# A fused two-layer transformer kernel: attention B takes its sets batch by batch, with set 0's first scores inside the last projection tiles and four output tiles inside the last rounds

## Chip, cores and metric

One NeuronCore of a Trainium2 chip runs the whole program. The metric is the device time of one execution in microseconds (us), median of several runs.

## What is computed

The input is x of shape (2, 512, 512): 1024 rows of 512, in eight tiles of 128 rows, four tiles a batch. Four layers follow one another, each added to x:

```
x = x + attention_a(layernorm(x), 4-bit codes and scales for q, k, v, o)   # 32 heads of 128, 8 kv heads
x = x + experts(layernorm(x), gate_w, lora_A, lora_B)                      # 8 experts, top 2, rank 64
x = x + attention_b(layernorm(x), Wq, Wk, Wv, Wo)                          # 32 heads of 16, 8 kv heads
x = x + experts(layernorm(x), gate_w, lora_A, lora_B)
```

Attention B, where the change lies:

```python
q, k = rope(x @ Wq), rope(x @ Wk); v = x @ Wv       # kv head j serves query heads 4j .. 4j+3
att = einsum(q, k) / sqrt(16), causal
probs = softmax(att)
out = einsum(probs, v) @ Wo
```

## The kernel before, in words

Each engine has its own program, written out by hand, and the engines meet at semaphores; no scheduler moves anything. TensorE (PE) does the matmuls into eight PSUM banks, VectorE (DVE) and ScalarE (ACT) empty them, GpSimd (POOL) works on SBUF alone. Numbers that need more than fp16 are kept as a high and a low half, and a product is three matmuls (`three`, L997 to L999).

Attention B has three stages.

**Projections**, a loop over the tiles t = 0 to 7. PE multiplies tile t with Wq (`wide` in pieces, `bq_ps`) and with Wk and Wv (`bkv_ps`), and between the pieces turns the rotated q and k of the tiles before (`stack_t`, L1277): six units of four blocks a tile, units 0 to 3 of q, 4 and 5 of k. DVE makes the rotation products (`rope_products`, L1876, L1877), POOL adds them (L660, L662) and takes the low half (L666, L671), ACT writes the high half (`stack_high`, L946 and L950) and copies v (`bv_done`). The turned units are copied to `qt_b` and `kt_b` by ACT (L962, `bt_act`) and, units 2 and 3 of tiles 0 to 5, by DVE (L1885, `bt_dve`). The units of tiles 6 and 7 use two banks in turn (`t_bank`: 4 and 7) and only ACT empties them. The normalized tiles are turned through banks 3 and 4 (`LN_BANK[2]`).

**Rounds.** There are 16 sets, each one kv head j and one batch b (`j, b = q // 2, q % 2`: both batches of a head, then the next head). For a set PE first makes the scores with queries on partitions, step by step (`b_scores(q, c, i)`: c is one of two pairs of heads, i the query tile; i = 2 also does i = 0), L1322 with the mask L1307. DVE takes the maxima (`b_max`, L1924 to L1927), POOL splits them in five steps into three bf16 terms (`b_split`, L687 to L695), PE turns them (`b_turn_max`, L1334), DVE copies them (`b_max_out`, L1934). PE then makes the scores again with keys on partitions, less the turned maxima (`b_keys(q, step)`, L1341, L1346, L1307), ACT takes the exps (`b_exps`, L768, L772), and PE multiplies with v (`b_pv(q, kt)`, L1408). ACT copies the result (`b_ctx_out`, L778), PE turns it back (`b_ctx_turn`, L1418) and DVE divides by the sums (`b_ctx`, L1909, L1911, `bctx`). `B_STEPS` is the table of the steps of scores and turned maxima; a step's place in it gives its two banks, 0 and 1 or 2 and 3 in turn, and the count of `bs_read` that it waits for: the step two places before must have been read. Round q has the keys of set q, scores of sets q + 1 and q + 2 and `b_pv` of set q - 1. Ahead of round 0 stands a prologue with all scores of set 0 and most of set 1.

**Output.** For the eight tiles: `turn` (L1202) turns a tile of `ctx_b` (m = NT + t, banks 2 and 0), `m_high` (ACT, L908) and `m_low` (DVE, L1815) write its halves, `second` multiplies with Wo into bank 6 or 7, DVE adds to x (`y_add`, L1821) and takes the statistics of the next layer norm (`ln_stats`, L1492 to L1496). Tiles 0 and 1 are turned in round 16 and tile 0 is multiplied at the end of that round; the other seven follow after round 17, then the experts.

The waits that matter here, as PE has them:

```python
                if at >= 2:
                    pe.wait_ge(bs_read, at - 1)          # b_scores
...
                    if t >= NT - 2:
                        held = (t, w - 2) if w >= 2 else (t - 1, w + 4)
                        pe.wait_ge(bt_act, act_units(*held))      # stack_t
...
                pe.wait_ge(mt_done, m + 1)               # second
```

## Time and profile before

| | |
|---|---|
| runs | 1033.1, 1034.91, 1030.29 us; median 1033.1 |
| profiled execution | 1035.46 us, its span 1033.7 us |
| mean granted clock of TensorE | 0.975 |
| busy | PE 966.7, DVE 794.8, ACT 614.7, POOL 591.2 us |
| attention B | from about 752 us of the span to about 980 us |

A page of the profile gives busy times and shares; the timeline gives single instructions with their start, their length and, in brackets, how long the engine stood idle before and what released it. PE's matmuls are pipelined: the distance between two starts, not the length of one, is what a matmul costs. Times below are us from the start of the span.

### The profile page before, as it was taken

What the parts mean: (1) busy time and instruction counts of PE and PEld (TensorE: products, weight loads), DVE (VectorE), ACT (ScalarE), POOL (GpSimd) and SP (SyncE); (2) the same over time, 40 slices, a digit from 0 to 9 for tenths busy, and PEclk for the clock granted to TensorE, in tenths of its full rate; (3) what the DMA queues carried; (4) which work ended last, traced back from release to release, by engine and by line L of the source; (5) the groups of instructions that cost most, each with busy time, mean ns of one, the idle gap of its engine ahead of it and who ended that gap; (6) DMA issues with size and microseconds to landing.
All of it is one profiled execution on the core that took longest, in us unless ns stands there. A gap on an engine that the chain in (4) does not pass through costs nothing.

```text
span 1033.7 us, 21645 instructions
## 1 busy us (share of the span) xinstructions
PE 966.7 (94%) x7747; PEld 534.9 (52%) x7747; DVE 794.8 (77%) x1856; ACT 614.7 (59%) x1350; POOL 591.2 (57%) x579
## 2 busy tenths in 40 slices
PE   3688999999999999999999999878999799998998
PEld 1244555555555555455555555435466455554554
DVE  5867887887887887887887888857786788883744
ACT  2266666676675765766666665543547588887131
POOL 3767976967867867868768776132778211110111
PEclk9888999999999999999999999989999799999999
DMA  8154575374464474574573572610000000000002
GB/s 288 51 174 127 108 180 132 88 198 122 79 195 117 90 199 114 95 199 95 114 199 82 127 160 70 160 26 1 1 2 2 2 3 3 3 2 2 1 2 82
DMA packets 179895, 95.48 MB, mean 92 GB/s; under 512 B 168032, under 2 KB 168544, under 8 KB 175200
## 3 DMA queue, kind: packets, MB, share of 16 engines
q1 hardware_dynamic: 170016, 49.64, 22.0%
q10 hardware_dynamic: 9792, 44.59, 13.3%
q8 instruction: 66, 1.08, 0.4%
q14 instruction: 21, 0.17, 0.1%
HBM read 50.17 MB, written 2.10 MB: 51 GB/s over the span
## 4 chain that ended last, share of the span: by engine, by line
PE 77%; DVE 8%; issue 5%; POOL 5%; ACT 4%; DMA 1%; SPq 0%; ACTq 0%; DVEq 0%; POOLq 0%
PE bank L997 15%; PE bank L998 15%; PE bank L999 15%; PE bank L1408 4%; PE bank L1084 3%; PE bank L1086 3%; PE bank L1085 3%; PE bank L1104 3%; PE bank L1105 3%; PE bank L1106 3%; PE bank L1341 2%; PE bank L1322 2%; PE bank L1346 2%; PE bank L1307 1%; DVE bank L1610 1%
## 5 line engine op out<-in xcount | busy, mean ns | idle before, releaser
L519 POOL TENSOR_TENSOR rt<-rt 128x512 f32<-128x512 f32 x80 | 100.9, 1266 | 140.6 <-DVE rt L1595 140.6
L1627 DVE SCALAR_TENSOR_TENSOR bw_hi<-bank,rden,bw_hi 128x128 f16<-128x128 f32 (+3 forms) x256 | 123.3, 544 | 61.2 <-ACT bw_hi L787 61.2
L756 ACT ACTIVATE bank<-bank,shift,c_score 128x128 f32<-128x128 f32 (+3 forms) x256 | 147.2, 604 | 2.1
L1610 DVE CUSTOM_DVE_ANT_0 bank<-bank,mask_w 128x512 f32<-128x512 f32 (+3 forms) x256 | 118.0, 518 | 21.8 <-PE bank L1086 21.5
L787 ACT ACTIVATE bw_hi<-bank,rden 128x128 f16<-128x128 f32 (+3 forms) x256 | 114.3, 535 | 25.7 <-DVE rden L1620 25.6
L751 ACT ACTIVATE shift<-smax,c_score 128x4 f32<-128x4 f32 x64 | 19.0, 297 | 163.5 <-DVE smax L1610 163.5
L997 PE MATMUL bank<-xt,wq_hi 128*128 128x512 f16 x256 | 98.9, 386 | 2.2 <-DVE rt L1595 1.8
L998 PE MATMUL bank<-xt,wq_hi 128*128 128x512 f16 x256 | 98.6, 385 | 0.0
L999 PE MATMUL bank<-xt,wq_lo 128*128 128x512 f16 x256 | 98.5, 385 | 0.0
L997 PE MATMUL bank<-wo_hi,arena 128*128 128x512 f16 x256 | 97.5, 381 | 0.6 <-DVE x L1639 0.6
L998 PE MATMUL bank<-wo_lo,arena 128*128 128x512 f16 x256 | 97.5, 381 | 0.0
L999 PE MATMUL bank<-wo_hi,arena 128*128 128x512 f16 x256 | 97.4, 380 | 0.0
L768 ACT ACTIVATE pt<-bank,c_score_b 128x512 f32<-128x512 f32 x128 | 81.0, 686 | 26.9 <-PE bank L1307 26.9
L526 POOL TENSOR_TENSOR arena<-rt,arena 128x512 f16<-128x512 f32 x80 | 92.1, 1156 | 6.5 <-ACT arena L740 5.7
L1084 PE MATMUL bank<-arena 128*128 128x512 f16 (+3 forms) x256 | 74.6, 304 | 16.4 <-DVE bw_hi L1627 8.4
L1104 PE MATMUL bank<-bw_lo,arena 128*128 128x512 f16 (+3 forms) x256 | 77.2, 302 | 7.4 <-DMA bw_lo<-bw_hi 7.0
L1085 PE MATMUL bank<-arena 128*128 128x512 f16 (+3 forms) x256 | 77.9, 304 | 0.0
L1105 PE MATMUL bank<-bw_lo,arena 128*128 128x512 f16 (+3 forms) x256 | 77.3, 302 | 0.0
L1086 PE MATMUL bank<-arena 128*128 128x512 f16 (+3 forms) x256 | 75.1, 305 | 0.0
L1927 DVE TENSOR_REDUCE smax_b<-bank 128x2 f32<-128x1024 f32 (+1 forms) x64 | 58.8, 954 | 20.2 <-PE bank L1307 20.1
L1106 PE MATMUL bank<-bw_lo,arena 128*128 128x512 f16 (+3 forms) x256 | 74.0, 302 | 0.0
L1593 DVE TENSOR_TENSOR rt<-bank,sin_a 64x512 f32<-64x512 f32 x80 | 55.5, 693 | 23.0 <-PE bank L999 21.1
(233 smaller groups left out, 2618.0 us busy)
## 6 DMA issues: line engine op xcount, KB each, us to landing
qcode<-in_q_codes ACTq DMA_DIRECT2D x8, 1024.0 KB, 5.0
qscale<-in_q_scales ACTq DMA_DIRECT2D x8, 1024.0 KB, 8.1
ocode<-in_o_codes ACTq DMA_DIRECT2D x7, 1024.0 KB, 4.9
oscale<-in_o_scales ACTq DMA_DIRECT2D x7, 1024.0 KB, 8.4
kvcode<-in_k_codes ACTq DMA_DIRECT2D x8, 256.0 KB, 8.7
kvcode<-in_v_codes ACTq DMA_DIRECT2D x8, 256.0 KB, 9.0
kvscale<-in_k_scales ACTq DMA_DIRECT2D x8, 256.0 KB, 9.0
kvscale<-in_v_scales ACTq DMA_DIRECT2D x8, 256.0 KB, 9.3
```

Of the source, the lines that this page charges most:

```text
L756: act.activation(a_rows(i, s), a_rows(i, s), ACT.Exp, bias=shift[:, s % 2, c:c + 1], scale=c_score[:, 0:1], accum_out=bank[3][:, SUMS_AT + ...
L787: act.activation(p_row[:, s % 2, HI_AT[i]:HI_AT[i] + P_STEP * i + 1:P_STEP], turned_back(i, s), ACT.Copy, scale=rden[:, s % 2, c:c + 1]).t ...
L997: pe.matmul(out_ap, a_hi, b_hi, start=(k == 0), stop=False)
L998: pe.matmul(out_ap, a_hi, b_lo, start=False, stop=False)
L999: return pe.matmul(out_ap, a_lo, b_hi, start=False, stop=(stop and k == n - 1))
L1084: pe.matmul(o_ap, q_hi[:, s, qs], k_hi[:, b, 0:w], start=True, stop=False)
L1085: pe.matmul(o_ap, q_hi[:, s, qs], k_lo[:, b, 0:w], start=False, stop=False)
L1086: mm = pe.matmul(o_ap, q_lo[:, s, qs], k_hi[:, b, 0:w], start=False, stop=True)
L1104: pe.matmul(o_ap, v_hi[:, b, vs], hi, start=(kt == 0), stop=False)
L1105: pe.matmul(o_ap, v_hi[:, b, vs], lo, start=False, stop=False)
L1610: dve.tensor_tensor_reduce(bank[bk][:, o:o + (i + 1) * P], bank[bk][:, o:o + (i + 1) * P], mask_w[:, S - (i + 1) * P:S], 1.0, LOWEST, ALU. ...
L1627: dve.scalar_tensor_tensor(out=p_row[:, s % 2, LO_AT[i]:LO_AT[i] + P_STEP * i + 1:P_STEP], in0=turned_back(i, s), scalar=rden[:, s % 2, c: ...
```

## The change

The sets are taken batch by batch (`set_place`: j = q % 8, b = q // 8), so that sets 0 to 7 need only tiles 0 to 3. Three steps of set 0's scores stand in projection tiles 6 and 7 on PE, and so do their maxima on DVE; these three steps use banks 3 and 4 (`EARLY`, `step_bank`), each waiting for the one before, and the units of tiles 6 and 7 use bank 5 for bank 4. The prologue is put in another order. Output tiles 0 and 1 are turned in round 15 and multiplied there, tile 2 is turned in round 15 and multiplied in 16, tile 3 is turned in 16 and multiplied in 17. Their results go to banks 1 and 3 (`y_bank`), and DVE writes both halves of them (`m_both`), adds and takes the statistics (`out_add`) within its rounds. Tiles 4 to 7 stay behind the rounds.

```diff
-B_STEPS = [(0, 0, 3), (0, 0, 2), (0, 0, 1), (0, 1, 3), (0, 1, 2), (0, 1, 1), (1, 0, 2), (0, "max", 0), (1, 0, 3),
+B_STEPS = [(0, 0, 3), (0, 0, 2), (0, 0, 1), (0, 1, 3), (0, 1, 2), (0, 1, 1), (1, 0, 2), (1, 0, 3), (0, "max", 0),
            (1, 0, 1), (1, 1, 3)]
...
+EARLY = 3
...
+def set_place(q):
+
+    return q % KV_HEADS, q // KV_HEADS
+
+
+def step_bank(at):
+
+    return 3 if at < EARLY else 2 * (at % 2)
+
+
+def y_bank(m):
+
+    return (1, 3)[m % 2] if NT <= m < NT + ST else 6 + m % 2
...
-    return ((2, 7) if t < NT - 2 else (4, 7))[unit % 2]
+    return ((2, 7) if t < NT - 2 else (5, 7))[unit % 2]
...
-                if q == SETS:
-                    m_high(NT, 1.0)
-                    m_high(NT + 1, 1.0)
...
-            for t in range(2, NT):
+            for t in range(ST, NT):
                 m_high(NT + t, 1.0)
...
+                    if (t, w) == (NT - 2, 0):
+                        pe.wait_ge(bv_done, NT - 1)
...
-                j, b = q // 2, q % 2
+                j, b = set_place(q)
                 at = STEP_AT[q, c, i]
-                if at >= 2:
-                    pe.wait_ge(bs_read, at - 1)
+                if at:
+                    pe.wait_ge(bs_read, at if at <= EARLY else at - 1)
...
+                if t == NT - 2:
+                    pe.wait_ge(xt_done, NT * 3)
+                    pe.wait_ge(bt_act, act_units(ST - 1, UNITS - 1))
+                    pe.wait_ge(bt_dve, dve_units(ST - 1, 3))
+                    b_scores(0, 0, 3)
+                if t == NT - 1:
+                    b_scores(0, 0, 1)
...
+                if t == NT - 2:
+                    b_scores(0, 0, 2)
             stack_t(NT - 2, (2, 3))
             pe.wait_ge(bt_act, act_units(NT - 3, UNITS - 1))
-            pe.wait_ge(bt_dve, dve_units(ST - 1, 3))
+            b_scores(0, 1, 3)
+            stack_t(NT - 2, (4, 5))
             pe.wait_ge(bq_mul, NT)
-            b_scores(0, 0, 3)
-            b_scores(0, 0, 2)
-            b_scores(0, 0, 1)
-            stack_t(NT - 2, (4, 5))
-            b_scores(0, 1, 3)
+            b_scores(0, 1, 2)
+            b_scores(0, 1, 1)
             stack_t(NT - 1, (0, 1))
...
-                if q == SETS:
-                    turn(NT, ctx_b[:, 0], bctx, 2 * KV_HEADS - 1)
-                    turn(NT + 1, ctx_b[:, 1], bctx, 2 * KV_HEADS - 1)
+                if q == SETS - 1:
+                    turn(NT, ctx_b[:, 0], bctx, KV_HEADS)
+                    turn(NT + 1, ctx_b[:, 1], bctx, KV_HEADS)
+                if q == SETS + 1:
+                    second(NT + 3, "b_o")
...
+                if q == SETS - 1:
+                    second(NT, "b_o")
...
+                if q == SETS - 1:
+                    turn(NT + 2, ctx_b[:, 2], bctx, KV_HEADS)
+                    second(NT + 1, "b_o")
                 if q == SETS:
-                    second(NT, "b_o")
-
-            for t in range(1, NT):
+                    turn(NT + 3, ctx_b[:, 3], bctx, KV_HEADS)
+                    second(NT + 2, "b_o")
+
+            turn(NT + ST, ctx_b[:, ST], bctx, SETS)
+            for t in range(ST, NT):
                 if t + 1 < NT:
-                    turn(NT + t + 1, ctx_b[:, t + 1], bctx, 2 * KV_HEADS - (t + 1 < ST))
+                    turn(NT + t + 1, ctx_b[:, t + 1], bctx, SETS)
...
+                if t == NT - 2:
+                    b_max(0, 0, 3)
+                if t == NT - 1:
+                    b_max(0, 0, 1)
+                dve.wait_ge(bq_ps, t + 1)
...
+            def m_both(m):
+
+                dve.wait_ge(mt_ps, m + 1)
+                dve.tensor_copy(mt_hi[:, m % 2], bank[MT_BANK[m % 2]][:]).then_inc(mthi_done, 1)
+                m_low(m, 1.0)
+
+            def out_add(t):
+                y_add(NT + t, t, c_out_b)
+                dve.wait_ge(y_added, NT + t + 1)
+                ln_stats(3, t)
...
+                if q == SETS - 1:
+                    m_both(NT)
+                    m_both(NT + 1)
+                    m_both(NT + 2)
+                    out_add(0)
                 if q == SETS:
-                    m_low(NT, 1.0)
-                    m_low(NT + 1, 1.0)
-            y_adds(NT, 1.0, c_out_b, 3)
+                    out_add(1)
+                    m_both(NT + 3)
+                    out_add(2)
+            out_add(3)
+            m_low(NT + ST, 1.0)
+            y_adds(NT, 1.0, c_out_b, 3, ST)
```

How this moves the instructions, at three places. Line numbers of the changed kernel differ: L1293 is `stack_t` (L1277 before), L1319 the scores (L1322), L1304 the mask (L1307), L1011 to L1013 `three` (L997 to L999), L1331 the turned maxima (L1334).

PE in projection tile 6, of the change: behind the first piece of the product with Wq stand two turned units, and now the scores (0, 0, 3).

```order
L1011 MATMUL bank<-bw_hi,xt 128x512
L1012 MATMUL bank<-bw_lo,xt 128x512
L1013 MATMUL bank<-bw_hi,xt 128x512
L1293 MATMUL bank<-ident_h,q_stack 128x128 x8
L1319 MATMUL bank<-kt_b,qt_b 128x512 x2
L1304 MATMUL bank<-sel 128x64 x4
```

The two rows L1319 and L1304 are new there; before, no scores stood inside the loop over tiles.

PE behind the last projection matmul, before:

```order
L1277 MATMUL bank<-ident_h,q_stack 128x128 x16
L1322 MATMUL bank<-kt_b,qt_b 128x512 x2
L1307 MATMUL bank<-sel 128x64 x4
L1322 MATMUL bank<-kt_b,qt_b 128x384 x2
L1307 MATMUL bank<-sel 128x64 x4
L1322 MATMUL bank<-kt_b,qt_b 128x128 x2
L1307 MATMUL bank<-sel 128x64 x4
L1322 MATMUL bank<-kt_b,qt_b 128x256 x2
L1307 MATMUL bank<-sel 128x64 x4
L1277 MATMUL bank<-ident_h,k_stack 128x128 x8
```

and now:

```order
L1293 MATMUL bank<-ident_h,q_stack 128x128 x16
L1319 MATMUL bank<-kt_b,qt_b 128x512 x2
L1304 MATMUL bank<-sel 128x64 x4
L1293 MATMUL bank<-ident_h,k_stack 128x128 x8
L1319 MATMUL bank<-kt_b,qt_b 128x384 x2
L1304 MATMUL bank<-sel 128x64 x4
L1319 MATMUL bank<-kt_b,qt_b 128x128 x2
L1304 MATMUL bank<-sel 128x64 x4
L1319 MATMUL bank<-kt_b,qt_b 128x256 x2
L1304 MATMUL bank<-sel 128x64 x4
```

Three steps of scores stood ahead of the units of k of tile 6 before; now one step does, and two come behind them.

DVE behind the last sets, before, from `b_ctx(14)` on:

```order
L1911 TENSOR_TENSOR ctx_b<-bank,rden_b 128x4x64
L1815 SCALAR_TENSOR_TENSOR mt_lo<-bank,mt_hi 128x512 x2
L1909 RECIPROCAL rden_b<-bank 128x16
L1911 TENSOR_TENSOR ctx_b<-bank,rden_b 128x4x64
L1821 SCALAR_TENSOR_TENSOR x<-bank,c_out_b,x 128x512
```

and now, from `out_add(2)` on:

```order
L1852 SCALAR_TENSOR_TENSOR x<-bank,c_out_b,x 128x512
L1523 BN_STATS bn<-x 128x6
L1525 BN_AGGR mv<-bn 128x2
L1527 TENSOR_SCALAR mv<-mv 128x1
L1925 RECIPROCAL rden_b<-bank 128x16
L1927 TENSOR_TENSOR ctx_b<-bank,rden_b 128x4x64
L1852 SCALAR_TENSOR_TENSOR x<-bank,c_out_b,x 128x512
L1523 BN_STATS bn<-x 128x6
L1525 BN_AGGR mv<-bn 128x2
L1527 TENSOR_SCALAR mv<-mv 128x1
L1846 SCALAR_TENSOR_TENSOR mt_lo<-bank,mt_hi 128x512 x2
```

The sums of tiles 2 and 3 (L1852) with their statistics now stand ahead of and behind `b_ctx(15)` (L1925, L1927), and the low halves of tiles 4 and 5 (L1846) stand behind both.

## Rows read from the trace of the kernel before

**Rows 1.** The page, busy us (share of the span) and instructions of TensorE.
```profile
PE 966.7 (94%) x7747; PEld 534.9 (52%) x7747; DVE 794.8 (77%) x1856; ACT 614.7 (59%) x1350; POOL 591.2 (57%) x579
```

**Rows 2.** Timeline of PE: start us, us, engine, line, operation, count [idle before].
```profile
826.48 1.06 PE L1408 MATMUL bank<-pt,bv 128*32 128x512 f32 x8
...
927.19 1.06 PE L1408 MATMUL bank<-pt,bv 128*32 128x512 f32 x8
```

**Rows 3.** Timeline of PE in the head.
```profile
798.40 0.61 PE L1277 MATMUL bank<-ident_h,q_stack 128*128 128x128 f16 x8
...
800.30 0.39 PE L1322 MATMUL bank<-kt_b,qt_b 64*128 64x512 f16 x2
...
800.58 0.33 PE L1322 MATMUL bank<-kt_b,qt_b 64*128 64x384 f16 x2
...
809.55 0.38 PE L1334 MATMUL bank<-ident_b,m_stack 128*128 128x128 bf16 x4 [1.44 <-DVE smax_b L1925]
...
810.72 0.61 PE L1346 MATMUL bank<-m_turned,sel 64*128 64x512 bf16 x2 [0.19 <-DVE m_turned L1934]
...
823.33 0.50 PE L1322 MATMUL bank<-kt_b,qt_b 64*128 64x384 f16 x2
```

**Rows 4.** Windows of PE in the head: stretch, us, busy, granted clock, DMA share, GB/s.
```profile
810.00:811.00 1.00, 0.81 (x10) 0.82 0.00 0
...
824.00:825.00 1.00, 1.00 (x26) 0.85 0.08 25
```

**Rows 5.** Timeline of ACT in the head.
```profile
800.16 1.06 ACT L946 ACTIVATE q_stack<-rq 128x1024 f16<-128x1024 f32 x1 [0.25 <-POOL rq L660]
...
801.80 1.07 ACT L962 ACTIVATE qt_b<-bank 128x512 f16<-128x512 f32 x2
...
806.46 1.08 ACT L962 ACTIVATE kt_b<-bank 128x512 f16<-128x512 f32 x2
```

**Rows 6.** Timeline of DVE in the head.
```profile
797.29 0.76 DVE L1876 TENSOR_TENSOR rq<-bank,sin_b 128x256 f32<-128x256 f32 x2 [1.58 <-PE bank L999]
...
800.79 1.23 DVE L1927 TENSOR_REDUCE smax_b<-bank 128x2 f32<-128x1024 f32 x1 [1.63 <-PE bank L1307]
801.93 0.95 DVE L1924 TENSOR_REDUCE smax_b<-bank 128x2 f32<-128x768 f32 x1
...
803.12 1.86 DVE L1927 TENSOR_REDUCE smax_b<-bank 128x2 f32<-128x512 f32 x2
```

**Rows 7.** Timeline of POOL in the head, first of five splits.
```profile
807.93 0.23 POOL L687 TENSOR_TENSOR m_stack<-smax_b,one 128x16 bf16<-128x16 f32 x1 [3.38 <-DVE smax_b L1927]
```

**Rows 8.** Timeline of PE in the tail.
```profile
942.69 0.34 PE L1341 MATMUL bank<-qt_b,kt_b 64*128 64x384 f16 x2 [0.41 <-ACT pt L768]
...
949.31 0.66 PE L1418 MATMUL bank<-ident,ctx_t 128*128 128x128 f32 x4 [0.92 <-ACT ctx_t L778]
950.77 1.97 PE L1202 MATMUL bank<-ident,ctx_b 128*128 128x128 f32 x8 [0.81 <-DVE ctx_b L1911]
952.67 3.00 PE L1408 MATMUL bank<-pt,bv 128*32 128x512 f32 x32
955.60 0.39 PE L997 MATMUL bank<-bw_hi,mt_hi 128*128 128x512 f16 x1
...
958.20 0.60 PE L1418 MATMUL bank<-ident,ctx_t 128*128 128x128 f32 x4
```

**Rows 9.** Windows of PE in the tail.
```profile
950.00:951.00 1.00, 0.23 (x1) 0.80 0.00 0
...
954.00:955.00 1.00, 1.00 (x16) 1.00 0.00 0
```

**Rows 10.** Timeline of DVE behind the rounds.
```profile
964.89 0.75 DVE L1821 SCALAR_TENSOR_TENSOR x<-bank,c_out_b,x 128x512 f32<-128x512 f32 x1 [0.54 <-PE bank L999]
...
966.69 0.68 DVE L1815 SCALAR_TENSOR_TENSOR mt_lo<-bank,mt_hi 128x512 f16<-128x512 f32 x1
967.92 0.75 DVE L1821 SCALAR_TENSOR_TENSOR x<-bank,c_out_b,x 128x512 f32<-128x512 f32 x1 [0.54 <-PE bank L999]
```

More of the change, by code:

```diff
@@ L1213, in second @@
                     ks = slice(k * P, (k + 1) * P)
-                    mm = three(bank[6 + m % 2][:], mt_hi[:, m % 2, ks], mt_lo[:, m % 2, ks], wh[:, k], wl[:, k], k, KT)
+                    mm = three(bank[y_bank(m)][:], mt_hi[:, m % 2, ks], mt_lo[:, m % 2, ks], wh[:, k], wl[:, k], k, KT)
                 mm.then_inc(y_ps, 1)
@@ L1386, in _ @@
-            b_scores(0, 1, 1)
+            b_scores(0, 1, 2)
+            b_scores(0, 1, 1)
+            stack_t(NT - 1, (0, 1))
+            b_scores(1, 0, 2)
+            stack_t(NT - 1, (2, 3))
+            b_scores(1, 0, 3)
+            stack_t(NT - 1, (4, 5))
+            b_turn_max(0)
+            pe.wait_ge(bv_done, NT)
+            b_keys(0, 0)
             pe.wait_ge(bt_act, act_units(NT - 1, UNITS - 1))
             pe.wait_ge(bt_dve, dve_units(NT - 3, 3))
-            pe.wait_ge(bv_done, NT)
@@ L1390, in _ @@
-            b_scores(1, 0, 2)
-            b_turn_max(0)
-            b_scores(1, 0, 3)
-            b_keys(0, 0)
             b_scores(1, 0, 1)
@@ L1397, in b_pv @@
             def b_pv(quad, kt):
-                j, b = quad // 2, quad % 2
+                j, b = set_place(quad)
                 if kt == 0:
@@ L1820, in y_add, with y_adds @@
                 dve.wait_ge(y_ps, m + 1)
-                dve.scalar_tensor_tensor(out=x[:, t], in0=bank[6 + m % 2][:], scalar=factor[:, 0:1], in1=x[:, t],
+                dve.scalar_tensor_tensor(out=x[:, t], in0=bank[y_bank(m)][:], scalar=factor[:, 0:1], in1=x[:, t],
                                          op0=ALU.mult, op1=ALU.add).then_inc(y_added, 1)
-            def y_adds(m0, scale, factor, after):
-                for t in range(NT):
-                    if t + 1 < NT and (t or m0 != NT):
+            def y_adds(m0, scale, factor, after, t0=0):
+                for t in range(t0, NT):
+                    if t + 1 < NT:
                         m_low(m0 + t + 1, scale)
@@ L1886, in stack_out @@
                                     bank[t_bank(t, w)][:].rearrange("p (c n) -> p c n", c=4)).then_inc(bt_dve, 1)
[L1888 to L1901 removed]
             def b_ctx(quad):
[L1906 removed]
+                j, b = set_place(quad)
                 ps = bank[CTX_BANK][:].rearrange("p (t h d) -> p t h d", t=ST, h=GROUP)
@@ L1918, in b_max @@
                 at = STEP_AT[q, c, i]
-                two = banks[:, 2 * (at % 2):2 * (at % 2) + 2]
+                two = banks[:, step_bank(at):step_bank(at) + 2]
                 dve.wait_ge(bs_ps, at + 1)
```

83 lines of the change are left out of this document (39 added, 44 removed).

## The prediction

> **What bounds the kernel now.** I read the page first: TensorE (PE) is busy for 94% of the span [rows 1], so only time in which PE waits, or runs at its lower clock, can be won; the change adds and removes no matmul. Next the chain of waits and PE's timeline, at the two ends of attention B. In between, the rounds are full: the first `b_pv` of a round comes at 826.48 in round 1 and at 927.19 in round 13, twelve rounds of 8.39 us with no wait of PE [rows 2]. Nothing in these rounds changes but the order of the sets (first batch first), which costs nothing: each set has the same matmuls, and PE covers them.
>
> The head is the stretch from the last projection matmul (798.40) to the first score of round 1 (823.33), 24.9 us [rows 3]. What can be won in it is waits, the longest 1.44 us ahead of `b_turn_max(0)` at 809.55 [rows 3], and a clock at half: in 810 to 811 the granted clock was 0.82, so it fell near 810.6, and it was 0.85 in 824 to 825, so it rose near 824.3 [rows 4]: 13.7 us at 1.2 GHz. Who is late there? ScalarE (ACT) copies q_stack and k_stack of tile 7 from 800.16 and then turned units until 807.5 [rows 5]; all twelve units of tiles 6 and 7 pass through two banks that ACT alone empties, some 0.55 us each. VectorE (DVE) has 14 reductions of scores, 1.14 us for i=3, 1.19 for i=2 by their starts [rows 6].
>
> The tail is the last three rounds. Waits of 0.41, 0.92 and 0.81 us stand there, and the eight transposes of tiles 0 and 1 took 1.90 us to the next start [rows 8]; the clock is at half in that stretch [rows 9], so at full clock it would be 0.95.
>
> **Part 1, scores of set 0 inside projection tiles 6 and 7.** Their matmuls last 0.28 us (i=3, 800.30 to 800.58 [rows 3]), 0.34 (i=2, by the columns) and 0.17 (i=1): 0.79 us later end of the projections. Their reductions, 1.14 + 1.19 + 0.6 = 2.9 us, move into DVE's idle time of these tiles: it waited 1.58 us for PE before the rotation products of tile 7 [rows 6], and the tile before alike. I walk through it. The i=3 reduction ends before tile 6's products are due. The i=2 reduction starts after k's products, near 794.2, ends near 795.4, and PE wants it read (all three steps use banks 3 and 4) at 795.3: 0.1 us. So tile 7's last matmul, the products and ACT's copies of q_stack come 0.87 us later.
>
> **Part 2, what follows in the head.** ACT's copy of unit 2 of tile 6, at 801.80 [rows 5], comes at 802.7. PE has only units 2 and 3 and `b_scores(0, 1, 3)` until then, and unit 4 needs that copy: **PE idles from about 801.5 to 803.4, 1.9 us**. Behind that wait stand `b_scores(0, 1, 2)` and (0, 1, 1). Going on with 0.55 us an ACT copy, 0.2 us from PE to a reader, and the reductions' prices: (0, 1, 1) is read at 806.45, POOL's five splits take 1.6 us (807.93 to the matmul at 809.55 [rows 3, 7]), `b_turn_max(0)` runs at 808.15 (before 809.55), and DVE copies it after (1, 0, 3), at 808.8. The first shifted maximum is then at 809.5 where it was at 810.72 [rows 3]: 1.2 us earlier, at full clock. From there DVE's reductions of sets 1 and 2 (four of them before `b_scores(2, 0, 3)`) lead until 813.6, and after them the scores, `b_keys` and ACT's exps take turns; at full clock round 1 would begin at 819.2, **4.1 us** earlier than 823.33. At half clock from 803.5 on I get 810.85 for the maximum and 823.2 for round 1, since each PE step doubles: **0.1 us** earlier. These are the bounds. No run shows the clock of the new order. I take 1.5 us, nearer to the lower one: the trace lost its clock after a wait of 1.44 us among matmuls as thin as these [rows 3, 4], and the new order has a longer one, earlier; but in the stretch where `b_turn_max(0)` stood alone PE now has more to do, so that part of the low clock should come back.
>
> The Trainium skill (TensorE: Matmul & The Clock Gate, A second HAM failure mode: psum-queue depth-cycling) says that a kernel which cycles PSUM banks, with short idle times of PE between groups of matmuls, moves back and forth between the two clocks and pays for it. This trace agrees in the head, where the clock fell behind short waits [rows 4]. By that rule alone the head would give the lower bound, and the sum would be 0.7 us.
>
> **Part 3, banks.** Units of tiles 6 and 7 use bank 5 for bank 4. The wait that it adds, `bv_done` of tile 6, is for a copy that ACT makes ahead of the units of that tile, so it is over when PE comes there. Nothing.
>
> **Part 4, the tail.** Eight transposes and the output tiles 0 and 1 (twelve matmuls a tile, 2.6 us by 955.60 to 958.20 [rows 8]) move into round 15, tile 2 into 16, tile 3 into 17. Round 15 then is PE-bound, its waits for ACT's exps (0.41 and some 0.2 of smaller ones) are filled, and so is the 0.92 for `ctx_t`. The copy of the high halves moves from ACT to DVE, at some 0.68 us like that of `mt_lo` [rows 10]. What DVE has queued is now late twice. First: from `turn(NT + 2)` DVE has the two halves of tile 2 (about 2.0 us to their end), the sum of tile 0 with its statistics (1.80 us from 964.89 to 966.69 [rows 10]), and then `b_ctx(14)`. PE needs 0.44 + 2.6 for the transposes and `second(NT + 1)`; from the start of `b_ctx_turn` to the matmul that waited for `bctx` it was 1.46 us (949.31 to 950.77 [rows 8]), so `bctx` comes at 4.5, hardly held up by a DVE that is free at 3.8, and `b_pv(15, 0)` waits **1.0 us** for it. Second: the first halves of tile 4 can be split only when `b_ctx(15)` is done, and its `m_low` stands behind `out_add(3)`, which needs `second(NT + 3)`: 0.2 + 1.80 + 0.68 = 2.7 us, beside which PE has just two groups of four transposes, 0.9. PE waits **1.8 us**. So 2.8 us of waits stand against 0.41 + 0.92 + 0.81 = 2.14 and 0.2 of waits, and 0.95 of low clock, 3.3 in all [rows 8]; with 0.1 more of low clock in the first `b_pv` behind them it is 3.4: **0.6 us** faster. From there each output tile takes 3.03 us as before (964.89 to 967.92 [rows 10]), and the experts follow unchanged. If the clock stays up it is 0.6; if it falls in the 1.8 us wait, a stretch like the 3.4 us from 950.6 to 954.0 [rows 9] costs half of it, 1.7: bounds 0.6 faster and 1.1 slower.
>
> **Sum.** 1.5 + 0.6 = 2.1 us. The profiled execution took 1035.46 us with a span of 1033.7, and 2.1 less is 1033.4. It is 2.4 above the median of the runs, 1033.1; the median goes to **1031.0**. The runs of before lie between 1030.29 and 1034.91; I take 0.5%, 5.2 us, as what this measurement can tell from no change.
>
> **Rivals.**
> *The clock stays at 2.4 GHz through the head.* For it: the early scores thicken PE's work in tiles 6 and 7, and the wait of 1.44 us is gone. Against it: the new wait at 801.5. It gives 4.1 + 0.3 (round 1 itself ran 0.3 us over 8.39) + 0.6 = 5.0 us, 1028.1.
> *ACT's queue gates the head.* Its copies begin 0.87 us later and everything behind waits as before; the low clock lasts as long as now. The head gives 0.1, the tail 0.6: 1032.4. In effect the early scores then do nothing for the time.
> *The clock, on the slower side.* It falls at 803.5 for 810.6 and comes back 3.4 us later (as long as the tail's low stretch), so round 1 starts 0.4 us later and 3.4 us of round 1 at half speed cost 1.7; and it falls in the wait ahead of `second(NT + 4)`, 1.1 slower. Together 3.2: 1036.3. It decides if PE's low stretches together exceed the 17.1 us of now (13.7 and 3.4) by more than some 3 us. For it: both new waits (1.9 and 1.8) are longer than any PE wait in these stretches now. Against it: at half speed the same thin matmuls fill more of PE's time, and the clock should return as it did at 824.3.
> *The set order* could change rounds 2 to 13 if it made a buffer late; rows 2 show no slack on PE there, but no wait either, and no dependency is nearer than before. I give it nothing.
>
> **How the numbers follow.** Forecast 0.47, clock up 0.15, ACT's queue 0.22, slower clock 0.16. The range, 1027.8 to 1035.3, takes in the first three with some 1 us of scatter, and more than half of the last. Faster by over 0.5% (under 1027.9) is half of the second case and a small part of the forecast, 0.11; slower by over 0.5% (over 1038.3) is a sixth of the last, 0.03; the rest, 0.86, is within.
>
> **What would show it.** Right, in order: the last projection transposes near 799.3; a PE wait of about 1.9 us for ACT near 801.5; the first `m_turned` matmul between 809.5 and 810.9; round 1 between 821 and 822.5; `b_pv(15, 0)` after a wait of 1.0 us for DVE; 1.8 us ahead of `second(NT + 4)`; 3.03 us a tile after it. Wrong: a clock at 1.0 throughout 803 to 825, a wait in tiles 6 or 7 above 0.3 us, or rounds other than 8.39.

## The result, and the profile after

The changed kernel takes 1029.7 us (median of 20 runs, 1028.2 to 1033.8) where the kernel before takes 1033.2 (20 runs, 1029.7 to 1034.9): 0.997 of its time, interval 0.9961 to 0.998, so 2.1 to 4.0 us faster. That lies within 0.5%, and in the range; the forecast was 2.1 us, it is 3.4 by the medians.

The profiled execution took 1030.97 us with a span of 1029.2. The page's row of TensorE, to be held against [rows 1]:

```profile
PE 961.0 (93%) x7747; PEld 532.6 (52%) x7747; DVE 796.9 (77%) x1860; ACT 612.3 (59%) x1346; POOL 591.1 (57%) x579
```

The same matmuls are busy for 5.7 us less. No matmul went away, so they ran less at half clock. Where? The timeline of PE through the last projection tiles and the head, as in [rows 3]:

```profile
785.37 0.60 PE L1021 MATMUL bank<-ident,xn 128*128 128x128 f32 x4
...
789.01 0.39 PE L1319 MATMUL bank<-kt_b,qt_b 64*128 64x512 f16 x2
...
793.64 0.34 PE L1319 MATMUL bank<-kt_b,qt_b 64*128 64x384 f16 x2
...
795.54 0.28 PE L1319 MATMUL bank<-kt_b,qt_b 64*128 64x256 f16 x2 [0.19 <-DVE smax_b L1941]
...
799.52 0.61 PE L1293 MATMUL bank<-ident_h,q_stack 128*128 128x128 f16 x8
800.60 0.89 PE L1293 MATMUL bank<-ident_h,q_stack 128*128 128x128 f16 x8 [0.47 <-ACT qt_b L979]
801.42 0.39 PE L1319 MATMUL bank<-kt_b,qt_b 64*128 64x512 f16 x2
...
803.51 1.00 PE L1293 MATMUL bank<-ident_h,k_stack 128*128 128x128 f16 x8 [1.65 <-ACT qt_b L979]
...
810.45 0.39 PE L1343 MATMUL bank<-m_turned,sel 64*128 64x512 bf16 x2 [0.67 <-DVE m_turned L1950]
...
820.24 0.34 PE L1319 MATMUL bank<-kt_b,qt_b 64*128 64x384 f16 x2 [0.25 <-DVE smax_b L1943]
...
823.07 1.06 PE L1430 MATMUL bank<-pt,bv 128*32 128x512 f32 x8
```

The three early steps stand at 789.01, 793.64 and 795.54, and the last of them waits 0.19 us for a reduction. The projections end at 799.52, and the wait that the new order adds is there, 1.65 us for ACT's copy of a turned unit. The first shifted maximum comes at 810.45, round 1 at 820.24 where it came at 823.33 [rows 3]. DVE takes the early reductions in what was idle time:

```profile
789.84 1.22 DVE L1943 TENSOR_REDUCE smax_b<-bank 128x2 f32<-128x1024 f32 x1
...
794.19 0.96 DVE L1940 TENSOR_REDUCE smax_b<-bank 128x2 f32<-128x768 f32 x1 [0.34 <-PE bank L1304]
...
798.42 0.75 DVE L1907 TENSOR_TENSOR rq<-bank,sin_b 128x256 f32<-128x256 f32 x2 [1.14 <-PE bank L1013]
```

It still waits 1.14 us for PE before the products of tile 7, where it waited 1.58 [rows 6]. Windows of PE (stretch, us, busy, granted clock, DMA share, GB/s) show the clock:

```profile
802.00:803.00 1.00, 0.00 (x0) 1.00 0.00 0
803.00:804.00 1.00, 0.49 (x6) 0.82 0.00 0
...
806.00:807.00 1.00, 0.90 (x10) 0.50 0.00 0
807.00:808.00 1.00, 1.00 (x22) 0.98 0.00 0
...
812.00:813.00 1.00, 0.38 (x14) 1.00 0.00 0
...
962.00:963.00 1.00, 0.00 (x0) 1.00 0.00 0
```

It falls near 803.6, behind the wait of 1.65 us, and is back near 807.0: 3.4 us at 1.2 GHz in place of 13.7 [rows 4]. It then stays up: the granted clock is 1.00 in the stretch from 812, where PE is busy for 0.38. In the tail, for [rows 8]:

```profile
938.69 1.04 PE L1216 MATMUL bank<-ident,ctx_b 128*128 128x128 f32 x8
...
952.50 2.36 PE L1430 MATMUL bank<-pt,bv 128*32 128x512 f32 x32 [0.90 <-DVE ctx_b L1927]
954.79 0.66 PE L1216 MATMUL bank<-ident,ctx_b 128*128 128x128 f32 x4
...
963.64 0.39 PE L1011 MATMUL bank<-bw_hi,mt_hi 128*128 128x512 f16 x1 [1.70 <-DVE mt_lo L1846]
...
966.68 0.38 PE L1011 MATMUL bank<-bw_hi,mt_hi 128*128 128x512 f16 x1
```

The two waits forecast for DVE's queue are there, 0.90 and 1.70 us. The 32 `b_pv` matmuls of set 15 take 2.29 us from start to start (952.50 to 954.79), where they took 2.93 (952.67 to 955.60 [rows 8]), and a tile then takes 3.04. What the 1.70 us waits for stands on DVE:

```profile
961.10 0.75 DVE L1852 SCALAR_TENSOR_TENSOR x<-bank,c_out_b,x 128x512 f32<-128x512 f32 x1 [0.52 <-PE bank L1013]
961.89 0.69 DVE L1523 BATCH_NORM_STATS2 bn<-x 128x6 f32<-128x512 f32 x1
...
962.90 1.28 DVE L1846 SCALAR_TENSOR_TENSOR mt_lo<-bank,mt_hi 128x512 f16<-128x512 f32 x2
```

The low half of tile 4 stands behind the sum of tile 3 and its statistics, 1.80 us. The rounds are unchanged: twelve of them take 8.39 us each as before, and PE's time from the first `b_pv` to the last turned maxima is 113.57 us, 113.58 before.

### The profile page after: what moved, and what is told of

It reads as the page before. It is cut to its first block, busy times and chain, and to the rows that moved or that the text cites. A ratio compares the mean times of both kernels' runs of the same rounds, so it can differ in the third digit from the quotient of the medians.

```text
span 1029.2 us, 21646 instructions
## 1 busy us (share of the span) xinstructions
PE 961.0 (93%) x7747; PEld 532.6 (52%) x7747; DVE 796.9 (77%) x1860; ACT 612.3 (59%) x1346; POOL 591.1 (57%) x579
## 3 DMA queue, kind: packets, MB, share of 16 engines
q8 instruction: 66, 1.08, 0.4%
## 4 chain that ended last, share of the span: by engine, by line
PE 76%; DVE 9%; POOL 5%; issue 5%; ACT 4%; DMA 1%; SPq 0%; ACTq 0%; DVEq 0%; POOLq 0%
PE bank L1011 15%; PE bank L1012 15%; PE bank L1013 15%; PE bank L1430 4%; PE bank L1098 3%; PE bank L1100 3%; PE bank L1099 3%; PE bank L1118 3%; PE bank L1120 3%; PE bank L1119 3%; PE bank L1338 2%; PE bank L1319 2%; PE bank L1343 2%; PE bank L1304 1%; DVE bank L1641 1%
## 5 line engine op out<-in xcount | busy, mean ns | idle before, releaser
L1011 PE MATMUL bank<-xt,wq_hi 128*128 128x512 f16 x256 | 98.8, 386 | 2.2 <-DVE rt L1626 1.8
L1013 PE MATMUL bank<-xt,wq_lo 128*128 128x512 f16 x256 | 98.4, 384 | 0.0
L1011 PE MATMUL bank<-wo_hi,arena 128*128 128x512 f16 x256 | 97.5, 381 | 0.6 <-DVE x L1670 0.6
L1013 PE MATMUL bank<-wo_hi,arena 128*128 128x512 f16 x256 | 97.3, 380 | 0.0
```

What stands on the lines that cost most here:

```text
L1011: pe.matmul(out_ap, a_hi, b_hi, start=(k == 0), stop=False)
L1013: return pe.matmul(out_ap, a_lo, b_hi, start=False, stop=(stop and k == n - 1))
```

## The experiments

What comes ahead of attention B varies by up to 4 us between executions of any of these kernels, so executions are compared by stretches of PE's timeline, each between instructions that all the kernels have: **A** from the last layer-norm transposes (785.37 here; 785.66 before) to the first shifted maximum, **B** from there to the first `b_pv`, the **tail** from the last turned maxima (936.64 here; 940.06 before) to the first gate matmul of the experts (975.76; 980.26). "Low" is the time at 1.2 GHz within A and B. A, B, the tail and "low" are read from the one profiled execution of each kernel; the medians and ratios are of all its runs, each ratio against runs of the kernel before that were taken with it.

| kernel | A | B | A + B | low, and where | tail | median us (runs) | ratio to before, interval |
|---|---|---|---|---|---|---|---|
| before | 25.06 | 15.76 | 40.82 | 13.7 (810 to 824) | 40.20 | 1033.2 (20) | |
| the change | 25.08 | 12.62 | 37.70 | 3.4 (803 to 807) | 39.12 | 1029.7 (20) | 0.997, 0.9961 to 0.998 |
| e1 | 25.35 | 13.22 | 38.57 | 3.4 (807 to 811) | 39.11 | 1031.6 (12) | 0.9991, 0.9976 to 1.0007 |
| e2 | 24.40 | 14.52 | 38.92 | 6.8 (812 to 819) | 37.66 | 1029.1 (12) | 0.9959, 0.9944 to 0.9974 |
| e3 | 25.11 | 14.95 | 40.06 | 10.2 (807 to 821, in two) | 37.67 | 1030.7 (12) | 0.9978, 0.9963 to 0.9993 |
| e4 | 25.05 | 15.12 | 40.17 | 13.6 (802 to 822, in two) | 39.12 | 1030.9 (12) | 0.998, 0.9964 to 0.9995 |
| e5 | 24.40 | 14.33 | 38.73 | 6.8 (812 to 819) | 39.13 | 1031.1 (12) | 0.9976, 0.9964 to 0.9988 |
| e6 | 25.08 | 13.99 | 39.07 | 3.4 (816 to 819) | 40.32 | 1030.4 (7) | 0.9969, 0.9956 to 0.9981 |
| e7 | 23.60 | 14.64 | 38.24 | 10.2 (800 to 817, in two) | 39.12 | 1029.9 (10) | 0.9964, 0.9949 to 0.9978 |
| e8 | 24.93 | 12.61 | 37.54 | 3.4 (801 to 805) | 37.59 | 1028.6 (6) | 0.9954, 0.9939 to 0.9969 |
| e9 | 23.62 | 14.65 | 38.27 | 10.2 (801 to 818, in two) | 37.59 | 1028.0 (6) | 0.9948, 0.9931 to 0.9964 |
| e10 | 23.62 | 14.66 | 38.28 | 10.2 (801 to 818, in two) | 37.66 | 1028.1 (6) | 0.9945, 0.9926 to 0.9964 |
| e11 | 24.41 | 12.61 | 37.02 | none | 39.11 | 1029.4 (6) | 0.9962, 0.9947 to 0.9977 |
| e12 | 22.92 | 12.95 | 35.87 | none | 37.58 | 1028.5 (5) | 0.994, 0.9926 to 0.9953 |

The stretches of one execution hold to 0.1 us where nothing differs (the tail is 39.11 to 39.13 in six kernels); the intervals of the ratios are some 3 us wide. So the stretches tell the steps apart and the ratios tell only the larger sums. Two kernels are called not separated where the intervals of their ratios overlap.

### Taking the change apart

**e1**: the new tail and set order, with the head of before (scores, banks and prologue).

```diff
-EARLY = 3
+EARLY = 0
...
+            pe.wait_ge(bt_dve, dve_units(ST - 1, 3))
+            pe.wait_ge(bq_mul, NT)
+            b_scores(0, 0, 3)
+            b_scores(0, 0, 2)
+            b_scores(0, 0, 1)
+            stack_t(NT - 2, (4, 5))
             b_scores(0, 1, 3)
-            stack_t(NT - 2, (4, 5))
-            pe.wait_ge(bq_mul, NT)
+            stack_t(NT - 1, (0, 1))
...
```

> The tail of the change with the head of before (sets by batch; no early scores; the prologue and banks of before). If the tail gives what the two traces show between the first keys of the last set and the first matmul of second(NT + 4), it is 1.1 us faster than before (27.2 us there before, 26.2 in the change). If the whole 3.4 us come from the head, no change. If the clock falls in the 1.7 us wait ahead of second(NT + 4), it is 0.6 us slower.

The tail is 39.11, 1.1 shorter than before, as expected; by the ratio e1 isn't separated from the kernel before. The head, with PE's instructions in the order of before (on the sets of the new order), took 38.57 where it took 40.82. The clock was low for 3.4 us there and not for 13.7:

```profile
807.00:808.00 1.00, 0.15 (x2) 0.93 0.00 0
...
811.00:812.00 1.00, 0.67 (x18) 0.86 0.00 0
```

The waits ahead of the first turned maxima are those of before, up to the 1.44 us (1.45 here). So the same head differs by 2.2 us from one execution to another, and what differs is its clock.

**e2**: the new head and set order, with the output tiles where they were.

```diff
-                if q == SETS - 1:
-                    turn(NT, ctx_b[:, 0], bctx, KV_HEADS)
-                    turn(NT + 1, ctx_b[:, 1], bctx, KV_HEADS)
+                if q == SETS:
+                    turn(NT, ctx_b[:, 0], bctx, KV_HEADS)
+                    turn(NT + 1, ctx_b[:, 1], bctx, KV_HEADS)
...
-                if q == SETS - 1:
-                    second(NT, "b_o")
...
+                if q == SETS:
+                    second(NT, "b_o")
...
```

> The head of the change with the tail of before. Theory: the head gives the larger part, 2.3 to 2.8 us faster than before, with the low clock in the head cut from some 13.7 us to some 3.4 us in most executions. Rival: the head gives the 0.1 us of the bound at half clock, and the tail all the rest.

The tail is 37.66, shorter than the change's by 1.46 us: without the moved output tiles it is better. The gain, 0.9959 or some 4 us, is more than the 2.3 to 2.8 us expected, since the shorter tail is in it; the low clock of the head was cut to 6.8 us and not to 3.4.

**e3**: the kernel before with the set order alone.

```diff
-                j, b = q // 2, q % 2
+                j, b = set_place(q)
...
                 if q == SETS:
-                    turn(NT, ctx_b[:, 0], bctx, 2 * KV_HEADS - 1)
-                    turn(NT + 1, ctx_b[:, 1], bctx, 2 * KV_HEADS - 1)
+                    turn(NT, ctx_b[:, 0], bctx, KV_HEADS)
+                    turn(NT + 1, ctx_b[:, 1], bctx, KV_HEADS)
...
```

> Before, with the sets taken batch by batch and nothing else. Theory: 0 us, within 0.3; the rounds are of 8.39 us as before. Rival: if the order of the sets itself saves a wait of set 1 for the copies of tile 7, up to 0.5 us faster.

My theory, that the order gives nothing, fell: 0.9978 (0.9963 to 0.9993), and a tail of 37.67, 2.5 us less than before. PE's timeline of e3 in the tail:

```profile
946.46 0.66 PE L1423 MATMUL bank<-ident,ctx_t 128*128 128x128 f32 x4 [0.92 <-ACT ctx_t L783]
946.96 1.04 PE L1207 MATMUL bank<-ident,ctx_b 128*128 128x128 f32 x8
947.92 2.36 PE L1413 MATMUL bank<-pt,bv 128*32 128x512 f32 x32
950.22 0.39 PE L1002 MATMUL bank<-bw_hi,mt_hi 128*128 128x512 f16 x1
```

From the transposes of `ctx_t` to the first output tile it is 3.76 us here and 6.29 before (949.31 to 955.60 [rows 8]). The wait of 0.92 is still there; the 0.81 is gone, since a batch-first order has finished batch 0 after set 7 and `turn(NT)` no longer waits for the division of set 14 next to it. With it went the low clock: the eight transposes take 0.96 and not 1.90, the 32 `b_pv` 2.30 and not 2.93. That is 0.81 + 0.94 + 0.63 = 2.4 of the 2.5. Both executions with the tail and the set order of before (before and e6, below) lost the clock there, for 3.4 us; none of the others did.

**e4**: the change without the early scores; their three steps stand behind the last projection tile, in the new prologue.

```diff
-EARLY = 3
+EARLY = 0
...
-                if t == NT - 2:
-                    b_scores(0, 0, 3)
-                if t == NT - 1:
-                    b_scores(0, 0, 1)
...
+            pe.wait_ge(bt_dve, dve_units(ST - 1, 3))
+            pe.wait_ge(bq_mul, NT)
+            b_scores(0, 0, 3)
+            b_scores(0, 0, 2)
+            b_scores(0, 0, 1)
             b_scores(0, 1, 3)
             stack_t(NT - 2, (4, 5))
-            pe.wait_ge(bq_mul, NT)
...
```

> The change without the early scores: set 0's first three steps stand behind the last projection tile again, the prologue is in the new order, the tail is the new one. Theory (the early scores matter, because they take 2.9 us of VectorE's reductions out of the head): the head gives at most half, so 1.0 to 2.0 us slower than the change. Rival (the new prologue's order does it, with the scores of set 1 spread among the turned units): as fast as the change within 0.4 us, since the projections then also end 1.4 us earlier.

A is 25.05 and 25.08 in the change, each with 3.4 us of low clock in it: the early scores do not bring the first shifted maximum nearer. Without them the projections end 1.4 us earlier, and PE then waits for their reductions behind it (0.99 and 0.85 us). B is 2.5 us longer, with 13.6 us of low clock in A and B together for 3.4. By the ratios the two kernels aren't separated (0.998 and 0.997). What the early scores give is thus bound up with where the clock falls, and is not shown.

### The clock

Theory after these four: the instructions moved are worth about 1 us in the head, and the rest is how long the clock is low and where. The rival: the clock only follows the longest wait, and filling that wait gives its low stretch back. The fillers below are matmuls on weights and a tile that lie in memory, into a free bank; nothing uses their results.

**e5**: eight fillers in the change's wait of 1.65 us.

```diff
             b_scores(0, 1, 3)
+            for _ in range(8):
+                pe.matmul(bank[4][:], xt_hi[:, 0, 0:P], bw_hi[:, 0:D], start=True, stop=True)
             stack_t(NT - 2, (4, 5))
```

> The change with eight extra matmuls of 128x512 (1.72 us at full clock, results unused) in the wait of PE for ACT ahead of the units of k of tile 6. If the clock falls there because PE stands idle, it stays at 2.4 GHz from 803 on, the low stretch of 3.4 us in the profile is gone, and the time is equal or up to 0.5 us less, since that stretch is led by ACT and VectorE anyway. If the low clock there costs what PE's doubled steps suggest, 0.8 us or more less. If idle time of PE has nothing to do with it, the clock falls as before and the time is 0.1 us more.

**e6**: seven fillers in the kernel before, in its wait of 1.44 us; no other instruction moves.

```diff
             b_scores(1, 0, 2)
+            for _ in range(7):
+                pe.matmul(bank[5][:], xt_hi[:, 0, 0:P], bw_hi[:, 0:D], start=True, stop=True)
             b_turn_max(0)
```

> The kernel before with seven extra matmuls of 128x512 (1.5 us) in the wait ahead of b_turn_max(0), results unused. Theory: the 13.7 us at 1.2 GHz cost the old head most of what the new one gains: with the clock up, round 1 starts 2.5 to 4 us earlier and the kernel is 2 to 3.5 us faster than before, with not one instruction moved. Rival: the head is led by VectorE's reductions in either case, and the clock is worth under 1 us; then the early scores and the order do the work.

PE's timeline of e6 at that place, and its windows:

```profile
807.22 1.68 PE L1392 MATMUL bank<-bw_hi,xt 128*128 128x512 f16 x7
808.74 0.39 PE L1334 MATMUL bank<-ident_b,m_stack 128*128 128x128 bf16 x4
```

```profile
812.00:813.00 1.00, 0.33 (x14) 1.00 0.00 0
814.00:815.00 1.00, 0.98 (x22) 1.00 0.00 0
816.00:817.00 1.00, 1.00 (x14) 0.50 0.00 0
```

The wait is full, A stays 25.08, and the clock falls at 816 and not at 810: 3.4 us low for 13.7, B 1.8 us shorter. One execution would not be enough for this, since e1 has the same head unfilled and low for 3.4 us too. The runs together are: the ratio is 0.9969 (0.9956 to 0.9981) with no instruction of the kernel moved, so at least 1.9 us, and each run has a mean granted clock, 0.985 on average over the seven of e6 and 0.980 over the 22 of the kernel before beside them. That 0.005 of 1030 us is, as an estimate, some 10 us less at 1.2 GHz, what the two profiles show too.

The same averages for others: 0.982 to 0.983 in e1 and e3 (12 runs each), 0.983 in e4 (12), 0.985 in the change (20), 0.987 in e11 (6). Two things follow. The new head is low for less time than the old one under the same tail: the change against e1 is 0.003, an estimate of some 6 us less at 1.2 GHz, though single runs of either spread over 0.978 to 0.990. And the profiles are single draws: that of before has a mean clock of 0.975, as low as any of its runs, that of e1 has 0.985, near the top of its own. So 13.7 us is probably more than the kernel before usually loses in its head, and 40.82 us more than that head usually takes; the averages are of the whole program and don't show where.

e5 gained nothing (0.9976 against 0.997, not separated): its clock was up at 803 to 807 and low at 812 to 819, A 0.7 shorter, B 1.7 longer. Nor is it shown that the filling did this. e2, with the same head and no filling, has the same A and the same low stretch; its windows:

```profile
803.00:804.00 1.00, 0.64 (x8) 1.00 0.00 0
...
812.00:813.00 1.00, 0.62 (x12) 0.70 0.00 0
814.00:815.00 1.00, 1.00 (x18) 0.50 0.00 0
```

So the wait of 1.65 us can be passed with the clock up (e2, e11) or not (the change, e8), with the same instructions; and the two heads that had kept their clock there, with nothing added behind the maxima (e2, e5), lost it at 812. For this head the rival falls. What each costs can be read off: 3.4 us low at 803 to 807 cost 0.7 us (A 25.08 for 24.40), and 6.8 us at 812 to 819 cost 1.7 to 1.9 (B 14.33 and 14.52 for 12.62). Where PE alone led it would be half of the low time, 1.7 and 3.4 (an estimate: at half clock each distance doubles, as 0.96 to 1.90 above). Here PE shares the lead with ACT. The exps of e2 start so on ACT:

```profile
815.15 1.26 ACT L785 ACTIVATE pt<-bank,c_score_b 128x512 f32<-128x512 f32 x2 [3.80 <-PE bank L1307]
817.08 1.26 ACT L785 ACTIVATE pt<-bank,c_score_b 128x512 f32<-128x512 f32 x2 [0.66 <-PE bank L1307]
819.11 1.26 ACT L785 ACTIVATE pt<-bank,c_score_b 128x512 f32<-128x512 f32 x2 [0.77 <-PE bank L1307]
```

and in the change, at full clock:

```profile
815.23 1.27 ACT L785 ACTIVATE pt<-bank,c_score_b 128x512 f32<-128x512 f32 x2 [3.02 <-PE bank L1304]
816.68 1.27 ACT L785 ACTIVATE pt<-bank,c_score_b 128x512 f32<-128x512 f32 x2 [0.18 <-PE bank L1304]
818.19 1.26 ACT L785 ACTIVATE pt<-bank,c_score_b 128x512 f32<-128x512 f32 x2 [0.25 <-PE bank L1304]
```

The steps are 1.93 and 2.03 us for 1.45 and 1.51, so at half clock two steps take 1.0 us more, which stands as longer waits of ACT for PE. PE's own wait for ACT between these steps gets shorter at half clock, first in e2, then in the change:

```profile
817.82 0.50 PE L1341 MATMUL bank<-qt_b,kt_b 64*128 64x384 f16 x2 [0.47 <-ACT pt L785]
```

```profile
817.42 0.34 PE L1338 MATMUL bank<-qt_b,kt_b 64*128 64x384 f16 x2 [0.62 <-ACT pt L785]
```

In such waits a part of the low time goes unpaid.

**e11**: the change with twelve fillers (2, 2, 3, 3, 2) in the waits of round 0, behind the maxima.

```diff
+            fill(0, 2)
             for q in range(SETS + 2):
...
                 if ahead2:
+                    fill(q, 2)
                     b_scores(q + 2, 0, 2)
+                    fill(q, 3)
                     b_scores(q + 2, 0, 3)
                 if here:
                     b_keys(q, 1)
+                fill(q, 3)
...
                     b_scores(q + 1, 1, 1)
+                fill(q, 2)
```

(`fill(q, n)` makes n of the matmuls where q is 0.)

> The change with twelve extra matmuls of 128x512 (2.6 us, results unused) in five waits of PE behind the first maxima, each shorter than its wait in the profile of the change (0.52, 0.62, 0.68, 0.79, 0.62 us). Theory: what the clock costs in the head, it costs there, behind the first turned maxima, where PE leads at half clock; with these waits filled it stays up there in every execution, the stretch from the first shifted maximum to the first b_pv is 12.6 us as in the profile of the change, and the median falls by 0.5 to 1.5 us. Rival: the fillers themselves stand in the way (0.5 us or more slower than the change) when the clock is low for another reason.

PE's timeline, two of the five groups:

```profile
812.42 0.82 PE L1445 MATMUL bank<-bw_hi,xt 128*128 128x512 f16 x3
...
814.10 0.82 PE L1445 MATMUL bank<-bw_hi,xt 128*128 128x512 f16 x3
```

B is 12.61, the change's 12.62: the extra matmuls cost nothing, as PE only waited there. The clock never fell in the head of this execution, and A + B is 37.02, 0.7 less than in the change. That 0.7 lies in A, ahead of every added matmul, so they don't account for it; what they may have done is keep the clock at 812, where e2 and e5 lost it. By the ratio, 0.9962 against 0.997, that can't be told, and the median fell by 0.4 us, less than the 0.5 to 1.5 expected.

### Repairs

**e7**: the change with its prologue in another order: `b_scores(0, 1, 2)` and (0, 1, 1) ahead of the units of k that wait for ACT.

```diff
             b_scores(0, 1, 3)
-            stack_t(NT - 2, (4, 5))
             pe.wait_ge(bq_mul, NT)
             b_scores(0, 1, 2)
             b_scores(0, 1, 1)
-            stack_t(NT - 1, (0, 1))
+            stack_t(NT - 2, (4, 5))
             b_scores(1, 0, 2)
-            stack_t(NT - 1, (2, 3))
+            stack_t(NT - 1, (0, 1))
             b_scores(1, 0, 3)
-            stack_t(NT - 1, (4, 5))
+            stack_t(NT - 1, (2, 3))
             b_turn_max(0)
+            stack_t(NT - 1, (4, 5))
```

> The change with b_scores(0, 1, 2) and (0, 1, 1) ahead of the units of k of tile 6, and the later scores each one place earlier. PE's wait of 1.65 us for ACT is cut to about 1.0, VectorE starts on (0, 1, 2) 2 us earlier, the maxima of set 0 are split as soon as POOL is done with tile 7. By the sum, the first shifted maximum comes up to 1.9 us earlier and the kernel is 1.0 to 1.9 us faster than the change. Rival: POOL's k_stack of tile 7 and ACT's queue lead, and it gains under 0.4 us.

The maximum does come 1.5 us earlier (A 23.60), and B loses it again: 14.64 for 12.62, with 6.8 us of low clock at 811 to 817. e9 and e10, with the same head, repeat both. The head is 0.5 us longer than the change's in the profiled execution, where 1.0 to 1.9 us less was expected; the ratios aren't separated (0.9964 and 0.997).

**e8**: the change with DVE's and PE's order in the tail mended: the turn and division of set 15 go ahead of tile 2's product and sum, the product of tile 3 behind the turn of tile 4, and the low half of tile 4 ahead of the sum of tile 3.

```diff
-                if q == SETS + 1:
-                    second(NT + 3, "b_o")
...
                     turn(NT + 3, ctx_b[:, 3], bctx, KV_HEADS)
+                    b_ctx_turn(SETS - 1)
                     second(NT + 2, "b_o")
 
             turn(NT + ST, ctx_b[:, ST], bctx, SETS)
+            second(NT + 3, "b_o")
...
                     m_both(NT + 3)
+                    b_ctx(SETS - 1)
                     out_add(2)
-            out_add(3)
             m_low(NT + ST, 1.0)
+            out_add(3)
```

> The change with b_ctx_turn(15) and b_ctx(15) ahead of second(NT + 2) and of out_add(2), turn(NT + 4) ahead of second(NT + 3), and m_low(NT + 4) ahead of out_add(3). Theory: the 1.70 us wait ahead of second(NT + 4) goes, 0.4 us of wait for ctx_t comes: 1.2 us faster than the change. Rival: the wait moves to another place on VectorE's queue, and it gains under 0.4 us.

Of the waits in the tail over 0.3 us, PE's timeline has one left; behind the `b_pv` matmuls `ctx_t` is turned ahead of the product, and no wait stands from there to the experts:

```profile
950.88 2.36 PE L1430 MATMUL bank<-pt,bv 128*32 128x512 f32 x32 [0.90 <-DVE ctx_b L1927]
953.17 0.66 PE L1216 MATMUL bank<-ident,ctx_b 128*128 128x128 f32 x4
953.96 0.66 PE L1440 MATMUL bank<-ident,ctx_t 128*128 128x128 f32 x4
...
957.04 0.60 PE L1216 MATMUL bank<-ident,ctx_b 128*128 128x128 f32 x4
```

The tail is 37.59, 1.53 us less than in the change, where 1.2 was expected: the new wait of 0.4 us for `ctx_t` didn't come. The ratio is 0.9954 (0.9939 to 0.9969), not separated from the change's 0.997.

**e9** is e7 and e8 together; **e10** is e7 with the tail of before under the new set order, as in e2; **e12** is e9 with the matmuls of e11. Their edits are those above.

> The prologue of e7 and the tail of e8 together. By the stretches of the traces: tail (last turned maxima to the first gate matmul of the experts) 37.6 us as in e8 against 39.1 in the change, head as in e7. If the two add, 1.5 to 2.5 us faster than the change. If the clock is lost where the new prologue is led by PE, as in e7's trace (low at 811 to 817), only the tail's 1.5.

> The prologue of e7 with the tail of before (all output tiles behind the sets, as in e2). e2 and e3 show 37.7 us for that tail against 40.2 before and 39.1 in the change. Theory (the order of the sets by batch, not the moved tiles, gives the tail its time, by letting turn(NT) go without the last sets): again 37.7 us, and as fast as e9 within 0.3. Rival (e2's tail was short by its clock): 38.5 or more.

> e9 (new prologue and new tail) with the twelve fillers of e11. Theory: e7, e9 and e10 have the first shifted maximum 1.5 us earlier than the change (23.6 us behind the last transposes of the layer norm, against 25.1), and lose it again to a low clock at 811 to 818 (14.6 us from there to the first b_pv, against 12.6). With the fillers the clock stays up there and that stretch is 12.6 to 13.2 us: the head 36.2 to 36.8 us against 38.3 in e9, and the median 1 to 2 us below e9's, 1026 to 1027. Rival: that stretch is led by VectorE's backlog and stays at 14 us or more at full clock; then no gain over e9.

The tails are 37.59 and 37.66: moving four output tiles into the rounds with every wait repaired, and not moving them at all, come to the same. With the late waits filled, e7's prologue keeps its gain: B is 12.95 for 14.64 to 14.66 in the three without. PE's timeline of e12:

```profile
808.65 0.38 PE L1331 MATMUL bank<-ident_b,m_stack 128*128 128x128 bf16 x4 [0.32 <-POOL m_stack L712]
...
809.82 0.39 PE L1343 MATMUL bank<-m_turned,sel 64*128 64x512 bf16 x2
```

This execution stands 1.5 us later ahead of the head (its last layer-norm transposes are at 786.90), and from those to the maximum it took 22.92, 0.7 less than in e9, since the clock did not fall at 801; the added matmuls come behind that. A + B is 35.87 us, 1.8 less than in the change and 5.0 less than before, the tail 37.58. The ratio is 0.994 (0.9926 to 0.9953), the lowest of all and below the change's interval; from e9 and e10 it isn't separated, and the median, 1028.5, is not the 1 to 2 us below e9's 1028.0 that was expected.

## Why the prediction held, and where it did not

**Part 1, the early scores.** That DVE takes them in idle time, and that PE waits 0.1 us for the third, was right (0.19). The price was mis-sized: 0.87 us later was forecast, and from the last layer-norm transposes to the last projection matmuls it is 14.15 us for 12.74, 1.4 later. The 0.79 was too small. From their first start to the start of what follows, the three inserted groups took 0.38 (789.01 to 789.39), 0.44 (793.64 to 794.08) and 0.28 us (795.54 to 795.82), 1.10 in all. The other 0.3 stands ahead of them: the eight transposes in front of each took 0.1 us more to the next start than at the same place before (0.80 at 788.21, 0.71 at 788.50 before), and in the third case the wait of 0.19 is in it.

**Part 2, the head.** The wait of 1.9 us came as 1.65, at its place. The maximum was forecast at 809.5 to 810.9 and came at 810.45, but from the transposes it is no earlier than before (A 25.08 and 25.06): the 1.2 us that my walk gave at full clock went into the 0.5 of Part 1 and into the stretch at half clock from 803.6. The term was 1.5 us and is 3.1 in the profiled executions (40.82 to 37.70), all of it behind the maxima. With 3.4 us of low clock in each, the head of before takes 38.57 (e1) or 39.07 (e6) and the new one 37.70 or 37.54 (e8): the moved instructions are worth some 0.9 to 1.5, by where the low stretch lies. The rest of the 3.1 is clock: the head of before took 40.82 us with 13.7 us low and 38.57 with 3.4 (e1). My bounds, 0.1 and 4.1, hold it; I took a value for a low stretch that stays long, and in this execution it was short. By the medians the new head gives 1.9 us (the change against e1) and 1.6 (e2 against e3), near the 1.5, but these differences carry some 2 us either way.

The Trainium skill (TensorE: Matmul & The Clock Gate, A second HAM failure mode: psum-queue depth-cycling) would have the clock go up and down through the head. This execution shows one fall, after 1.65 us: six waits of 0.34 to 0.79 us from 811.86 to 818.93 left it at 1.00. In e2 and e5, with waits of that kind in the same place, it did fall there, and in e4, e7, e9 and e10 it fell twice (801 to 804 and 811 to 818 in e7). What decides between them no run here shows.

**Part 3, banks.** Nothing was forecast; no wait stands ahead of the first units of tile 6 (788.21).

**Part 4, the tail.** Both new waits were right: 1.0 forecast and 0.90 measured, 1.8 and 1.70, and the clock stayed up in the second (1.00 at 962). The term was 0.6 and is 1.08 (40.20 to 39.12). It was mis-sized mainly at one point: the low clock in the last `b_pv` of before was put at 0.1, and it was 0.64 (2.93 for 2.29).

**The set order is the step that failed.** For rounds 2 to 13 "I give it nothing" was right, 8.39 us each. But the order was priced there alone. The gain that Part 4 gives to the moved output tiles (the 0.81 us wait for `b_ctx(14)` and the low clock behind it) belongs to the order: e3, which moves no output tile, has all of it and a tail 2.5 us shorter. The moved tiles then give 1.45 of that back, since their work on DVE stands ahead of `b_ctx(14)`, and `b_ctx(15)` and the low half of tile 4 behind it; e2 and e10 do without them and e8 repairs them, to the same 37.6 to 37.7. The sum of the tail came near because the package was walked through as one; it hid that one half of the change undoes part of the other.

**Rivals.** The clock did not stay up through the whole head, though the time came near that case's 1028.1. ACT's queue did not hold the head back as a whole: it is 3.1 us shorter, not 0.1. But one half of that rival is what A shows: the first shifted maximum comes no earlier than before, with the early scores (25.08) or without (25.05 in e4). The slower clock did not come: it was low for 3.4 us in these stretches and not for over 17.1, and the second new wait cost no clock.

**The sum.** Forecast 2.1; between the profiled executions head and tail give 3.1 + 1.1 = 4.2, the medians 3.4. So the forecast of the time is near, and partly by luck: it gives the set order nothing, and it takes as the usual case a profiled execution of before that lost more clock than most (its mean clock was 0.975, that of the runs 0.980). Of the 2.1 us by which the profiles exceed the forecast, 0.5 is the tail, and the rest, in the head, follows the clock of two single executions: e1 has the head of before with a quarter of its low time.

## What to carry to other kernels

Price each part of a combined change against a version that holds only the other parts: here a reordering alone was worth more in the tail than it was together with the work moved behind it. Give the clock a term and a range of its own: in this head each microsecond at half clock cost 0.2 to 0.3 us and the same instructions were low for 3.4 us or for 13.7, so one profile does not price it, and the mean clock of many runs is the better guide. Where waits between thin matmuls can't be removed, a few wide matmuls into a free bank can stand in them at no cost that e11 could show (12.61 us with, 12.62 without), and they are worth a timed run.
